# Grouped attention: probabilities divided before the transposes, value products with exchanged operands

## The chip, the cores and the metric

The kernel runs on one core of a Trainium2 chip. The metric is device time in microseconds (us) of one execution, the median over runs. A core has five engines that work side by side, each through its own queue in order: TensorE (PE; its weight loads are listed as PEld), VectorE (DVE), ScalarE (ACT), GpSimd (POOL) and SyncE (SP). They are kept in step by semaphores, which an instruction raises when it is done and for which another waits.

## The reference

Eight sublayers, each added to the residual x of shape (4, 256, 256): attention and feed-forward in turn, four times. The change touches two of the attentions, called l1x (grouped, causal, with rotated queries and keys) and l3x (grouped, over a context, with biases and a mask). Both have 16 query heads and 4 key heads of 128 columns. Cut to what matters:

```
q = rms_norm(x @ wq)                          # 16 heads of 128
k, v = rms_norm(keys), values                 # 4 heads, each for 4 query heads
scores = einsum('blhd,bmhd->bhlm', q, k) * scale + mask
probs = softmax(scores)
out = einsum('bhlm,bmhd->blhd', probs, v).reshape(B, L, 16 * 128)
x = x + out @ wo
```

Everything is f32. There are 512 keys in l3x; l1x has 512 context keys and the 256 of its own sequence with a causal mask, so that its first 128 queries see 640 and its second 128 see 768.

## The kernel before, in words

One function, `grouped_attention` (L351), builds both sublayers: `rope=True` is l1x and `rope=False` is l3x. Each of the four batches has a projection phase and a unit phase. In the projection phase, `project` (L729) makes keys, values and queries, which are normalised and transposed. In l1x ScalarE moves a projection out of PSUM (L639), in l3x VectorE does, since it adds the bias there (L474); the move of a value projection waits until the value products of the batch before are done.

A unit is one head for one tile of 128 queries: 32 units `u` a batch, `U`, and four units that share a key head and a tile form a group `n`, 8 a batch. The steps of a unit, with x = b * U + u the running number:

- `scores` (L770, TensorE): two (l3x) or five (l1x) instructions into one of two banks `ps_s`.
- `maximum` (L532, VectorE): the negated largest score; in l3x the scan also adds the mask and writes `masked`.
- exponential (L702, ScalarE): `probs`, one of two buffers, with the row sums `rsum`.
- `transpose_probs` (L790, TensorE): 4 to 6 transposes into `ps_t`. In l1x one buffer serves all units, so the transposes of a unit wait for the copy of the unit before (`lag` 1); in l3x there are two halves.
- `take_probsT` (L549, VectorE): the copy to `probsT`.
- `values` (L802, TensorE): with a transposed tile as the stationary operand and v as the moving one, summed over the key tiles into `ps_o[:, h, :]`, queries on the partitions.

Once a group, after its four units: `normalise_heads` (L559, VectorE) takes the reciprocals of four row sums and multiplies `ps_o` by them into `heads`; `transpose_heads` (L814, TensorE) makes four transposes into `ps_m`; ScalarE copies them to `headsT` (L709); `output` (L823, TensorE) multiplies with `wo`; `add_output` (L569, VectorE) adds to the residual.

No planner is at work: each engine's order is written out in its own `unit_step(b, u)`, which runs for u from 0 to U + 3. TensorE's has scores of u, transposes of u - 1, values of u - 2, and at its turns the heads and the output. The first two units' scores are issued at the end of the projection phase. Beside the last four steps of a batch (u from U to U + 3) run the first four steps of the next batch's projection phase. Beside l1x's units, the other engines also prepare the weights of the next sublayer (`ahead`).

Of the kernel before, what the change touches and what calls it, by code (L numbers as in the profile page):

```python
# [350 lines left out]
def grouped_attention(nc, w, resid, semaphores, shared_in, name, rope, biased, eps):  # L351


    with ExitStack() as ctx:
# [18 lines left out]
        if biased:  # L373
# [5 lines left out]
        probs, probsT = sb("probs", [P, 2, KT * P]), sb("probsT", [P, 2, KT, P])  # L379
        heads, headsT = sb("heads", [P, 2, REP, HD]), sb("headsT", [P, 2, REP, P])  # L380
# [17 lines left out]
         probsT_psum, probsT_ready, av_done, heads_ready, headsT_psum, headsT_ready, y_ready, y_added) = (  # L398
# [4 lines left out]
                "heads_ready", "headsT_psum", "headsT_ready", "y_ready", "y_added"))  # L403
# [38 lines left out]
        def _(dve):  # L442
# [116 lines left out]
            def normalise_heads(b, n):  # L559
                lo, hi = n * REP, (n + 1) * REP  # L560
                dve.wait_ge(av_done, b * U + hi)
                c = link(nc.vector.reciprocal(rinv[:, lo:hi], rsum[:, lo:hi]))
                dve.wait_ge(dve_chain, c)
                if b * NG + n >= 2:
                    dve.wait_ge(headsT_psum, b * NG + n - 1)
                nc.vector.tensor_tensor(heads[:, n % 2], ps_o[:],
                                        rinv[:, lo:hi].unsqueeze(2).broadcast_to([P, REP, HD]), ALU.mult).then_inc(heads_ready, 1)
# [10 lines left out]
            def unit_step(b, u):  # L578
                if u < U:
                    maximum(b, u)  # L580
                if 1 <= u <= U:
                    take_probsT(b, u - 1)
                if u >= 5 and (u - 5) % REP == 0 and (u - 5) // REP < NG:
                    normalise_heads(b, (u - 5) // REP)
                if u >= 7 and (u - 7) % REP == 0:
                    add_output(b, (u - 7) // REP)
# [47 lines left out]
        def _(act):  # L634
# [58 lines left out]

            def unit_step(b, u):
                if u < U:
# [3 lines left out]
                    if x >= 2:  # L699
                        act.wait_ge(probsT_psum, x - 1)  # L700
                    src = ps_s[:, u % 2, 0:keys(j)] if rope else masked[:, u % 2]
                    nc.scalar.activation(probs[:, u % 2, 0:keys(j)], src, ACT.Exp, bias=negmax[:, u:u + 1],  # L702
                                         scale=query_rs(u) if rope else -1.0, accum_out=rsum[:, u:u + 1]).then_inc(probs_ready, 1)
                if u >= 6 and (u - 6) % REP == 0:
                    n = b * NG + (u - 6) // REP
                    act.wait_ge(headsT_psum, n + 1)
                    if n >= 2:
                        act.wait_ge(y_ready, n - 1)
                    nc.scalar.copy(headsT[:, n % 2].rearrange("p h q -> p (h q)"), ps_m[:]).then_inc(headsT_ready, 1)  # L709
# [16 lines left out]
        def _(pe):  # L726
# [116 lines left out]
            def unit_step(b, u):  # L843
# [4 lines left out]
                if 2 <= u < U + 2:  # L848
                    values(b, u - 2)
# [1710 lines left out]
```

## Time and profile before

| what | value |
|---|---|
| median of 3 runs | 1977.59 us |
| lowest, highest | 1976.38, 1979.03 us |
| the profiled execution's own time | 1976.78 us |
| its span in the trace | 1975.0 us |
| mean granted TensorE clock | 0.969 of full speed |
| stretch of l1x in the span | about 262 to 918 us |
| stretch of l3x in the span | about 1300 to 1808 us |

The trace shows one profiled execution. Times in it are counted from the span's start. A matmul's duration overlaps that of its neighbours, since the array is pipelined, so what one costs is read from the distance of two starts. "[1.55 <-ACT l1x_probs L702]" behind a row says that the engine sat idle for 1.55 us before it and that this instruction ended the wait.

### The profile page before, as it was taken

The numbers are of one execution on the slowest core, as the hardware profiler recorded it, in microseconds if no ns is written. First come the engines' busy times: TensorE is split into PE (matmuls) and PEld (weight loads), VectorE is DVE, ScalarE is ACT, GpSimd is POOL, SyncE is SP. The second block draws the span as 40 slices with busy tenths as digits, with TensorE's granted clock in tenths as the row PEclk, the third lists the DMA queues.
The fourth block names the chain that finished last, engine by engine and source line by source line (L and its number), as shares of the span: only waits on it lengthen the run. The fifth ranks groups of instructions, "written<-read, shape, count | busy, mean of one in ns | idle before, by whom it ended". The sixth has DMA issues, their size and how long they took to land. (4 is left out here: it accounts for less than half of the span.)

```text
span 1975.0 us, 28694 instructions
## 1 busy us (share of the span) xinstructions
PE 1796.7 (91%) x10260; PEld 1230.2 (62%) x10260; DVE 1185.7 (60%) x2571; ACT 786.9 (40%) x1639; POOL 290.2 (15%) x308
## 2 busy tenths in 40 slices
PE   5899999999999999998688877599999999998998
PEld 3455556875885885785445554456757667576555
DVE  4533257657657665666777775876575665754422
ACT  2211154445336335434577565444343343432110
POOL 1022221003023022111101340800000000000212
PEclk9899999999999999999899998899999999998999
DMA  6043020000000000002200002130000000000210
GB/s 248 19 143 138 28 76 1 1 11 1 1 1 12 1 1 0 1 1 97 76 1 12 2 1 104 58 121 1 1 11 1 11 1 1 1 1 0 60 47 33
DMA packets 21771, 65.61 MB, mean 33 GB/s; under 512 B 2960, under 2 KB 6000, under 8 KB 19200
## 3 DMA queue, kind: packets, MB, share of 16 engines
q1 hardware_dynamic: 21632, 63.79, 9.1%
q8 instruction: 84, 1.38, 0.3%
q14 instruction: 55, 0.45, 0.1%
HBM read 62.43 MB, written 1.34 MB: 32 GB/s over the span
## 5 line engine op out<-in xcount | busy, mean ns | idle before, releaser
L702 ACT ACTIVATE l1x_probs<-l1x_ps_s,l1x_small 128x640 f32<-128x640 f32 (+1 forms) x128 | 119.9, 937 | 273.2 <-DVE l1x_small L541 273.2
L810 PE MATMUL l1x_ps_o<-l1x_v,l1x_probsT 128*128 128x128 f32 x1408 | 178.0, 275 | 0.0
L539 DVE TENSOR_REDUCE l1x_small<-l1x_ps_s 128x1 f32<-128x640 f32 (+1 forms) x128 | 114.0, 891 | 104.1 <-PE l1x_ps_s L787 103.8
L702 ACT ACTIVATE l3x_probs<-l3x_masked,l3x_small 128x512 f32<-128x512 f32 x128 | 92.5, 723 | 197.5 <-DVE l3x_small L546 197.5
L810 PEld LDWEIGHTS l1x_ps_o<-l1x_v,l1x_probsT 128*128 128x128 f32 x1408 | 167.4, 192 | 1.4 <-issue 1.4
L810 PE MATMUL l3x_ps_o<-l3x_v,l3x_probsT 128*128 128x128 f32 x1024 | 136.0, 276 | 0.0
L546 DVE CUSTOM_DVE_ANT_0 l3x_masked<-l3x_ps_s,weights 128x512 f32<-128x512 f32 x128 | 88.2, 691 | 79.1 <-PE l3x_ps_s L784 79.1
L784 PE MATMUL l1x_ps_s<-l1x_kT,l1x_qT 128*128 128x512 f32 x256 | 134.6, 608 | 0.0
L784 PE MATMUL l3x_ps_s<-l3x_kT,l3x_qT 128*128 128x512 f32 x256 | 131.0, 593 | 0.0
L810 PEld LDWEIGHTS l3x_ps_o<-l3x_v,l3x_probsT 128*128 128x128 f32 x1024 | 124.5, 192 | 1.6 <-issue 1.4
L1203 PE MATMUL l0f_ps_u<-l0f_xnT,weights 128*128 128x512 f32 (+1 forms) x272 | 124.0, 601 | 0.0
L1107 POOL TENSOR_TENSOR l3f_h<-l3f_h,l3f_gate 128x512 f32<-128x512 f32 x22 | 27.8, 1265 | 644.1 <-DMA l3f_gate<-l3f_gate_rows 545.6
L2138 ACT ACTIVATE l2x_probs<-l2x_masked,l2x_negmax 128x512 f32<-128x512 f32 x128 | 92.0, 721 | 72.0 <-DVE l2x_negmax L1980 71.8
L557 DVE COPY l1x_probsT<-l1x_ps_t 128x640 f32<-128x640 f32 (+1 forms) x128 | 112.8, 881 | 5.8 <-PE l1x_ps_t L799 5.5
L2264 PE MATMUL l2x_ps_t<-ident,l2x_probs 128*128 128x128 f32 x512 | 74.8, 284 | 36.1 <-ACT l2x_probsT L2144 32.7
L799 PEld LDWEIGHTS l3x_ps_t<-ident,l3x_probs 128*128 128x128 f32 x512 | 63.5, 140 | 70.7 <-issue 44.8
L799 PE MATMUL l1x_ps_t<-ident,l1x_probs 128*128 128x128 f32 x704 | 98.8, 274 | 6.2 <-ACT l1x_probs L702 6.2
L1203 PE MATMUL l3f_ps_u<-l3f_xnT,weights 128*128 128x512 f32 (+1 forms) x224 | 103.0, 606 | 0.0
L1980 DVE CUSTOM_DVE_ANT_0 l2x_masked<-l2x_ps_s,weights 128x512 f32<-128x512 f32 x128 | 84.5, 686 | 28.5 <-PE l2x_ps_s L2256 28.2
L2264 PEld LDWEIGHTS l2x_ps_t<-ident,l2x_probs 128*128 128x128 f32 x512 | 55.0, 141 | 73.2 <-ACT l2x_probs L2138 50.4
L557 DVE COPY l3x_probsT<-l3x_ps_t 128x512 f32<-128x512 f32 x128 | 87.8, 686 | 6.7 <-PE l3x_ps_t L799 6.7
L1063 DVE SCALAR_TENSOR_TENSOR l0f_h<-l0f_th,l0f_ps_u 128x512 f32<-128x512 f32 (+1 forms) x34 | 23.3, 687 | 112.8 <-ACT l0f_th L1137 112.8
(414 smaller groups left out, 3532.8 us busy)
## 6 DMA issues: line engine op xcount, KB each, us to landing
l0f_gate<-l0f_gate_rows SPq DMA_DIRECT2D x32, 256.0 KB
weights<-in_ctxT SPq DMA_DIRECT2D x10, 512.0 KB, 4.1
weights<-in_l0f_d SPq DMA_DIRECT2D x1, 2176.0 KB, 23.6
weights<-in_l0f_g SPq DMA_DIRECT2D x1, 2112.0 KB, 15.4
weights<-in_l0f_u SPq DMA_DIRECT2D x1, 2112.0 KB, 19.9
l0x_ctxT<-in_ctxT SPq DMA_DIRECT2D x4, 512.0 KB, 9.0
l0x_ctx<-in_ctx SPq DMA_DIRECT2D x4, 512.0 KB, 9.7
weights<-in_l1x_wq SPq DMA_DIRECT2D x1, 2048.0 KB, 8.0
```

Source lines behind the costliest of these rows:

```text
L539: c = link(nc.vector.tensor_reduce(negmax[:, u:u + 1], ps_s[:, u % 2, 0:keys(j)], AX_X, ALU.max, negate=True))
L546: nc.vector.tensor_tensor_reduce(masked[:, u % 2], ps_s[:, u % 2, 0:M], mask[:, j], -1.0, 3e38, ALU.add, ALU.min, negmax[:, u:u + 1]).then ...
L557: nc.vector.tensor_copy(probsT[:, u % 2, 0:n, :].rearrange("p k q -> p (k q)"), src).then_inc(probsT_ready, 1)
L702: nc.scalar.activation(probs[:, u % 2, 0:keys(j)], src, ACT.Exp, bias=negmax[:, u:u + 1], scale=query_rs(u) if rope else -1.0, accum_out=r ...
L784: last = nc.tensor.matmul(ps_s[:, u % 2, 0:M], lhs, kT[:, g, 0:M], start=True, stop=True)
L799: last = nc.tensor.transpose(ps_t[:, at + k * P:at + (k + 1) * P], probs[:, u % 2, k * P:(k + 1) * P], ident[:])
L810: last = nc.tensor.matmul(ps_o[:, h, :], probsT[:, u % 2, k, :], v[:, k, g * HD:(g + 1) * HD], start=(k == 0), stop=(k == n - 1))
L1107: nc.gpsimd.tensor_tensor(h[:, n % R, :], h[:, n % R, :], gate[:, i % GR, :], ALU.mult).then_inc(gated_ready, 1)
L1203: last = nc.tensor.matmul(ps_u[0:r, n % 2, half, :], wt[:, c, k * P:k * P + r], xnT[:, hf, c, :], start=(c == 0), stop=(c == C - 1))
L1980: nc.vector.tensor_tensor_reduce(masked[:, u % 4], ps_s[:, i], mask_all[:, b * TB + j], -1.0, 3e38, ALU.add, ALU.min, negmax[:, u:u + 1]). ...
L2138: nc.scalar.activation(probs[:, u % 3], masked[:, u % 4], ACT.Exp, bias=negmax[:, u:u + 1], scale=-1.0).then_inc(probs_ready, 1)
L2264: last = nc.tensor.transpose(ps_t[:, u % 2, k * P:(k + 1) * P], probs[:, u % 3, k * P:(k + 1) * P], ident[:])
```

## The change

ScalarE, in a new step `share`, multiplies each unit's `probs` in place by the reciprocal of its row sum, which VectorE takes unit by unit in a new step `invert_sum`. The tile that is transposed is then already divided. The value products take v as the stationary operand and the transposed probabilities as the moving one, so `ps_o` holds head columns on the partitions and queries along the row: the layout that `headsT` needs. `normalise_heads`, `transpose_heads` and the tile `heads` go; ScalarE's copy to `headsT` reads `ps_o`. `probs` has three buffers in place of two, and transposes, copies and values each come one step later.

```diff
@@ -376,8 +376,8 @@
         xnT = sb("xnT", [P, C, S])
         raw, squares = sb("raw", [P, 3, REP, HD]), sb("squares", [P, 2, REP, HD])
         unit, turned = sb("unit", [P, 2, REP, HD]), sb("turned", [P, 2, REP, HD]) if rope else None
-        probs, probsT = sb("probs", [P, 2, KT * P]), sb("probsT", [P, 2, KT, P])
-        heads, headsT = sb("heads", [P, 2, REP, HD]), sb("headsT", [P, 2, REP, P])
+        probs, probsT = sb("probs", [P, 3, KT * P]), sb("probsT", [P, 2, KT, P])
+        headsT = sb("headsT", [P, 2, REP, P])
         kT = sb("kT", [P, NKV, KT * P])
         v = sb("v", [P, KT, NKV * HD])
         qT = sb("qT", [P, TB, NH, P])
...
@@ -556,15 +556,9 @@
                 src = ps_t[:, 0:n * P] if rope else ps_t[:, u % 2 * 512:u % 2 * 512 + M]
                 nc.vector.tensor_copy(probsT[:, u % 2, 0:n, :].rearrange("p k q -> p (k q)"), src).then_inc(probsT_ready, 1)
 
-            def normalise_heads(b, n):
-                lo, hi = n * REP, (n + 1) * REP
-                dve.wait_ge(av_done, b * U + hi)
-                c = link(nc.vector.reciprocal(rinv[:, lo:hi], rsum[:, lo:hi]))
-                dve.wait_ge(dve_chain, c)
-                if b * NG + n >= 2:
-                    dve.wait_ge(headsT_psum, b * NG + n - 1)
-                nc.vector.tensor_tensor(heads[:, n % 2], ps_o[:],
-                                        rinv[:, lo:hi].unsqueeze(2).broadcast_to([P, REP, HD]), ALU.mult).then_inc(heads_ready, 1)
+            def invert_sum(b, u):
+                dve.wait_ge(probs_ready, b * U + u + 1)
+                nc.vector.reciprocal(rinv[:, u:u + 1], rsum[:, u:u + 1]).then_inc(rinv_ready, 1)
 
             def add_output(b, n):
                 dve.wait_ge(y_ready, b * NG + n + 1)
@@ -576,12 +570,12 @@
                 nc.vector.tensor_tensor(row, ps_m[:, 0:D], row, ALU.add).then_inc(y_added, 1)
 
             def unit_step(b, u):
+                if 1 <= u <= U:
+                    invert_sum(b, u - 1)
                 if u < U:
                     maximum(b, u)
-                if 1 <= u <= U:
-                    take_probsT(b, u - 1)
-                if u >= 5 and (u - 5) % REP == 0 and (u - 5) // REP < NG:
-                    normalise_heads(b, (u - 5) // REP)
+                if 2 <= u < U + 2:
+                    take_probsT(b, u - 2)
                 if u >= 7 and (u - 7) % REP == 0:
                     add_output(b, (u - 7) // REP)
 
@@ -691,22 +685,31 @@
                 if i - 3 in norm:
                     take_unitT(b, norm[i - 3])
 
+            def share(b, u):
+
+                x = b * U + u
+                value = probs[:, x % 3, 0:keys(tile(u)[1])]
+                act.wait_ge(rinv_ready, x + 1)
+                nc.scalar.activation(value, value, ACT.Copy, scale=rinv[:, u:u + 1]).then_inc(shares_ready, 1)
+
             def unit_step(b, u):
+                if 1 <= u <= U:
+                    share(b, u - 1)
                 if u < U:
                     g, j, h = tile(u)
                     x = b * U + u
                     act.wait_ge(max_ready, x + 1)
-                    if x >= 2:
-                        act.wait_ge(probsT_psum, x - 1)
+                    if x >= 3:
+                        act.wait_ge(probsT_psum, x - 2)
                     src = ps_s[:, u % 2, 0:keys(j)] if rope else masked[:, u % 2]
-                    nc.scalar.activation(probs[:, u % 2, 0:keys(j)], src, ACT.Exp, bias=negmax[:, u:u + 1],
+                    nc.scalar.activation(probs[:, x % 3, 0:keys(j)], src, ACT.Exp, bias=negmax[:, u:u + 1],
                                          scale=query_rs(u) if rope else -1.0, accum_out=rsum[:, u:u + 1]).then_inc(probs_ready, 1)
                 if u >= 6 and (u - 6) % REP == 0:
                     n = b * NG + (u - 6) // REP
-                    act.wait_ge(headsT_psum, n + 1)
+                    act.wait_ge(av_done, (n + 1) * REP)
                     if n >= 2:
                         act.wait_ge(y_ready, n - 1)
-                    nc.scalar.copy(headsT[:, n % 2].rearrange("p h q -> p (h q)"), ps_m[:]).then_inc(headsT_ready, 1)
+                    nc.scalar.copy(headsT[:, n % 2], ps_o[:]).then_inc(headsT_ready, 1)
 
             for b in range(B):
                 for i in range(LEAD if b else 0, NP + 3):
@@ -790,13 +793,13 @@
             def transpose_probs(b, u):
                 g, j, h = tile(u)
                 x = b * U + u
-                pe.wait_ge(probs_ready, x + 1)
+                pe.wait_ge(shares_ready, x + 1)
                 lag = 1 if rope else 2
                 if x >= lag:
                     pe.wait_ge(probsT_ready, x - lag + 1)
                 at = 0 if rope else u % 2 * 512
                 for k in range(keys(j) // P):
-                    last = nc.tensor.transpose(ps_t[:, at + k * P:at + (k + 1) * P], probs[:, u % 2, k * P:(k + 1) * P], ident[:])
+                    last = nc.tensor.transpose(ps_t[:, at + k * P:at + (k + 1) * P], probs[:, x % 3, k * P:(k + 1) * P], ident[:])
                 last.then_inc(probsT_psum, 1)
 
             def values(b, u):
@@ -804,24 +807,20 @@
                 x = b * U + u
                 pe.wait_ge(probsT_ready, x + 1)
                 if h == 0 and x >= REP:
-                    pe.wait_ge(heads_ready, x // REP)
+                    pe.wait_ge(headsT_ready, x // REP)
                 n = keys(j) // P
                 for k in range(n):
-                    last = nc.tensor.matmul(ps_o[:, h, :], probsT[:, u % 2, k, :], v[:, k, g * HD:(g + 1) * HD],
+                    last = nc.tensor.matmul(ps_o[:, h, :], v[:, k, g * HD:(g + 1) * HD], probsT[:, u % 2, k, :],
                                             start=(k == 0), stop=(k == n - 1))
                 last.then_inc(av_done, 1)
 
-            def transpose_heads(b, n):
+            def output(b, n):
                 x = b * NG + n
-                pe.wait_ge(heads_ready, x + 1)
+                pe.wait_ge(headsT_ready, x + 1)
                 if x:
                     pe.wait_ge(y_added, x)
-                for h in range(REP):
-                    last = nc.tensor.transpose(ps_m[:, h * P:(h + 1) * P], heads[:, n % 2, h, :], ident[:])
-                last.then_inc(headsT_psum, 1)
-
-            def output(b, n):
-                pe.wait_ge(headsT_ready, b * NG + n + 1)
+                if n == 0:
+                    pe.wait_ge(xnT_ready, b + 1)
                 if ahead and b * NG + n == SUM_AT:
                     ahead.total(pe, ps_m[:, D:D + 3 * PIECES])
                 g = n // TB
@@ -843,12 +842,10 @@
             def unit_step(b, u):
                 if 2 <= u < U:
                     scores(b, u)
-                if 1 <= u <= U:
-                    transpose_probs(b, u - 1)
                 if 2 <= u < U + 2:
-                    values(b, u - 2)
-                if u >= 6 and (u - 6) % REP == 0:
-                    transpose_heads(b, (u - 6) // REP)
+                    transpose_probs(b, u - 2)
+                if 3 <= u < U + 3:
+                    values(b, u - 3)
                 if u >= 7 and (u - 7) % REP == 0:
                     output(b, (u - 7) // REP)
 
```

## Rows read from the trace of the kernel before

**Rows 1.** The page, part 1: busy time, share of the span, instructions.

```profile
PE 1796.7 (91%) x10260; PEld 1230.2 (62%) x10260; DVE 1185.7 (60%) x2571; ACT 786.9 (40%) x1639; POOL 290.2 (15%) x308
```

**Rows 2.** Instructions of line L820, both layers: shortest, median and longest in ns.

```profile
L820 PE MATMUL l1x_ps_m<-ident,l1x_heads x128: 272/273/329, 327.4 to 915.3; 128*128 128x128 f32 x128
...
L820 PE MATMUL l3x_ps_m<-ident,l3x_heads x128: 272/273/331, 1352.3 to 1804.3; 128*128 128x128 f32 x128
```

**Rows 3.** Time line, l1x group: start us, duration us, engine, line, [idle before].

```profile
364.98 1.02 PE L784 MATMUL l1x_ps_s<-l1x_kT,l1x_qT 128*128 128x512 f32 x2
...
366.32 0.82 DVE L539 TENSOR_REDUCE l1x_small<-l1x_ps_s 128x1 f32<-128x640 f32 x1 [0.56 <-PE l1x_ps_s L787]
...
367.31 0.81 DVE L557 COPY l1x_probsT<-l1x_ps_t 128x640 f32<-128x640 f32 x1
367.43 0.88 ACT L702 ACTIVATE l1x_probs<-l1x_ps_s,l1x_small 128x640 f32<-128x640 f32 x1 [1.55 <-DVE l1x_small L541]
...
368.01 1.02 PE L784 MATMUL l1x_ps_s<-l1x_kT,l1x_qT 128*128 128x512 f32 x2
368.21 0.19 ACT L702 ACTIVATION_READ_ACCUMULATOR l1x_probs<-l1x_ps_s,l1x_small 128x1 f32 x1
...
370.81 0.60 PE L820 MATMUL l1x_ps_m<-ident,l1x_heads 128*128 128x128 f32 x4
...
371.25 1.02 PE L784 MATMUL l1x_ps_s<-l1x_kT,l1x_qT 128*128 128x512 f32 x2
```

**Rows 4.** Time line, two units of l3x.

```profile
1391.75 1.02 PE L784 MATMUL l3x_ps_s<-l3x_kT,l3x_qT 128*128 128x512 f32 x2
...
1392.81 0.69 DVE L546 CUSTOM_DVE_ANT_0 l3x_masked<-l3x_ps_s,weights 128x512 f32<-128x512 f32 x1 [0.89 <-PE l3x_ps_s L784]
...
1393.55 0.72 ACT L702 ACTIVATE l3x_probs<-l3x_masked,l3x_small 128x512 f32<-128x512 f32 x1 [1.38 <-DVE l3x_small L546]
...
1393.94 1.02 PE L784 MATMUL l3x_ps_s<-l3x_kT,l3x_qT 128*128 128x512 f32 x2
```

**Rows 5.** Time line, first unit of a batch in l1x.

```profile
474.97 0.20 ACT L702 ACTIVATION_READ_ACCUMULATOR l1x_probs<-l1x_ps_s,l1x_small 128x1 f32 x1
...
475.22 0.76 PE L799 MATMUL l1x_ps_t<-ident,l1x_probs 128*128 128x128 f32 x5 [1.55 <-ACT l1x_probs L702]
...
477.57 1.28 PE L810 MATMUL l1x_ps_o<-l1x_v,l1x_probsT 128*128 128x128 f32 x10
```

**Rows 6.** Time line, first unit of a batch in l3x.

```profile
1465.38 0.69 ACT L679 ACTIVATE l3x_qT<-l3x_ps_t,l3x_small 128x512 f32<-128x512 f32 x1 [0.39 <-PE l3x_ps_t L767]
...
1466.58 0.19 ACT L702 ACTIVATION_READ_ACCUMULATOR l3x_probs<-l3x_masked,l3x_small 128x1 f32 x1
...
1466.82 0.66 PE L799 MATMUL l3x_ps_t<-ident,l3x_probs 128*128 128x128 f32 x4 [1.48 <-ACT l3x_probs L702]
...
1468.61 1.06 PE L810 MATMUL l3x_ps_o<-l3x_v,l3x_probsT 128*128 128x128 f32 x8
```

**Rows 7.** Time line, end of the last batch in l1x.

```profile
913.91 0.18 DVE L562 RECIPROCAL l1x_small<-l1x_small 128x4 f32<-128x4 f32 x1 [1.72 <-PE l1x_ps_o L810]
...
915.57 0.58 ACT L709 COPY l1x_headsT<-l1x_ps_m 128x512 f32<-128x512 f32 x1 [6.40 <-PE l1x_ps_m L820]
...
916.20 2.00 PE L829 MATMUL l1x_ps_m<-weights,l1x_headsT 128*128 128x256 f32 x8 [0.68 <-ACT l1x_headsT L709]
```

**Rows 8.** Time line, end of the first batch in l3x.

```profile
1426.39 1.88 PE L746 MATMUL l3x_ps_s<-weights 128*128 128x512 f32 x4
...
1428.11 0.60 PE L820 MATMUL l3x_ps_m<-ident,l3x_heads 128*128 128x128 f32 x4
...
1428.31 0.69 DVE L481 TENSOR_TENSOR l3x_v<-l3x_ps_s,weights 128x512 f32<-128x512 f32 x1 [0.81 <-PE l3x_ps_s L746]
...
1430.80 2.00 PE L829 MATMUL l3x_ps_m<-weights,l3x_headsT 128*128 128x256 f32 x8 [0.38 <-ACT l3x_headsT L709]
```

**Rows 9.** Windows: length, busy us of PE, PEld, DVE, ACT, POOL; PEclk; DMA; GB/s.

```profile
468.20:471.60 3.40, 3.40 (x11) 2.29 (x12) 3.23 (x7) 1.22 (x4) 1.93 (x2) 0.50 0.02 5
...
1464.70:1468.10 3.40, 1.92 (x10) 1.24 (x11) 1.73 (x5) 2.38 (x6) 0.00 (x0) 1.00 0.00 0
```

More of the change, by code:

```diff
@@ L397, in grouped_attention @@
          log_ready, rs_ready, unit_ready, unitT_psum, unitT_ready, scores_ready, max_ready, probs_ready,
-         probsT_psum, probsT_ready, av_done, heads_ready, headsT_psum, headsT_ready, y_ready, y_added) = (
+         probsT_psum, probsT_ready, av_done, rinv_ready, shares_ready, headsT_ready, y_ready, y_added) = (
             sem(n) for n in (
@@ L402, in grouped_attention @@
                 "scores_ready", "max_ready", "probs_ready", "probsT_psum", "probsT_ready", "av_done",
-                "heads_ready", "headsT_psum", "headsT_ready", "y_ready", "y_added"))
+                "rinv_ready", "shares_ready", "headsT_ready", "y_ready", "y_added"))
         mv = shared_in["moments"]
```

## The prediction

> **What bounds the kernel now.** I read the page first, then the time line of one steady group in each of the two layers, then the time lines where a batch's first unit starts and where its last one ends. On the page the reader sees TensorE busy for 91% of the span and ScalarE for 40% [rows 1]. Busy TensorE alone proves nothing, since a pipelined matmul's duration covers that of its neighbours. The proof is the spacing. In layer l1x the score block of one unit starts at 364.98 and that of the next at 368.01, 3.03 us later [rows 3], and the blocks between follow each other without a gap. In l3x a unit takes 1393.94 - 1391.75 = 2.19 us [rows 4]. That is what the instructions themselves need: at 0.11 us spacing four transposes take 0.44 and eight value instructions 0.88, which leaves 0.86 for the scores. So inside the units the next thing TensorE waits for is itself, and VectorE and ScalarE have slack. That slack is the chain scan, exponential, transposes, which runs in the shadow of other units' products. The exceptions are the start of a batch, where TensorE waits 1.5 us for the first exponential [rows 5, 6], and the end of a layer, where it waits for the division of the heads [rows 7].
>
> **Removed: the transposes of the heads.** There are 128 such instructions in l1x and the same number in l3x [rows 2]. A group of four holds the engine from 370.81 to 371.25, 0.44 us [rows 3]. 64 groups x 0.44 = 28.2 us, in the engine that bounds, with nothing to take their place. The row's median duration is 273 ns each, four of which would be 1.09 us, but they overlap, so I price by the spacing. The Trainium skill, TensorE: Matmul & The Clock Gate, section Part 4: PE-mode transpose, gives about 275 ns for one transpose in a kernel; the trace agrees with that as a duration (273 ns). Taken as the cost, it would make this term 256 x 0.275 = 70 us, an estimate from that page, and the forecast about 1915.
>
> **Value products with operands exchanged.** Both operands are 128x128 f32, so number, shape and passes stay: 0 us. If the load of v as the stationary operand were slower than that of the probabilities, it would show in every unit. The nearest row is the output product, which already loads f32 tiles of activations against a moving weight; I see no cause for a difference. Cover: the loads run beside the products.
>
> **VectorE.** It loses, per group of four, a reciprocal (0.18, [rows 7]) and the 128x512 product, and gains four reciprocals of one column. These do not occur in the trace; from below it is near nothing, from above 0.18 as for four columns. I take 0.18, with 0.05 us from the end of the exponential to the reader (474.97 + 0.20 = 475.17 to TensorE's 475.22, [rows 5]) and 0.03 to the next instruction: 0.26 in all. The load is hidden. Its place in the queue is the matter: each reciprocal stands ahead of the next unit's scan and waits for the exponential just before it. So a closed loop appears: scan, exponential, reciprocal, scan. Its length in l1x: 367.43 - 366.32 = 1.11 from scan to exponential, 368.21 + 0.19 - 367.43 = 0.97 for the exponential with its sum, 0.26: 2.34 us against TensorE's 3.03 [rows 3]. In l3x: 0.74 [rows 4], 0.72 + 0.09 for the exponential, 0.26: 1.81 us against 2.19. Hidden in both, by 0.7 and 0.4 us a unit; if that cover were gone, the excess would be paid by 128 units a layer.
>
> **ScalarE.** 256 passes that scale the probabilities in place. None is in the trace. From below, a 128x512 copy without a per-row factor takes 0.58 [rows 7]; from above, the exponential of the same tile, 0.72 in l3x [rows 4] and 0.88 at 640 columns in l1x [rows 3]. I take the upper ones, because they too read a per-row operand. ScalarE then has 0.81 + 0.72 + 0.58/4 = 1.7 us a unit in l3x, where TensorE has 2.19 plus the output's share, so this is hidden as well. Queued behind the scaling stands the next exponential, but that waits anyway for the scan, which runs beside the scaling (0.74 against 0.72). The transposes of a unit come one step later than before, so they ask for the scaled tile more than 1 us after it is there.
>
> **Copy of the products to headsT.** The same copy as before, from another bank. Behind it on TensorE stands the next group's first value product, a unit's scores and transposes later (0.86 + 0.44 in l3x against 0.2 + 0.58): hidden. It is shown uncovered at the end of a layer. There the stretch from the reciprocal's start, 913.91, to the output, 916.20, is 2.29 us; in its place stands the copy, 0.58 + 0.05. Saved 1.66, of which 0.44 is counted above: 1.2 a layer, **2.4 us** together.
>
> **Start of a batch: a longer fill.** Here nothing covers the loop. In l1x the first exponential ends at 475.17, and the first value product starts at 477.57, with no gap between [rows 5]. In the changed order: reciprocal to 475.43, scan 1.11 to 476.54, second exponential 0.97 to 477.51, its reciprocal 0.26 to 477.77, third scan (0.99 to the start of the copy, [rows 3]) to 478.76, and only then the copy of the first transposes, 0.81, to 479.57. The second transposes, which share one buffer, need that copy: 5 x 0.11 = 0.55, so the first value product starts at about 480.15. By then TensorE has done one score block more than before: a unit's 3.03 less its five transposes and twelve value instructions, 3.03 - 17 x 0.11 = 1.16. Lost: 480.15 - 477.57 - 1.16 = 1.4 us a batch. In l3x: first exponential ends 1466.58 + 0.19 = 1466.77 [rows 6], reciprocal 1467.03, scaling 0.72 to 1467.75 beside the scan (0.74 to 1467.77), second exponential 0.81 to 1468.58, reciprocal 1468.84, third scan and copy 2 x 0.69 (both 128x512 passes, as the one in [rows 8]) to 1470.22 against 1468.61, less the 0.86 of one score block: 0.75. The query's last move, which ends at 1465.38 + 0.69, holds the third scores until then but not longer. Four batches each: 5.6 + 3.0 = **8.6 us** given back. From below this is nothing, if the fill hides; I keep that end for the range.
>
> **End of a batch in l3x.** The last value products now come after the next batch's second projection, and VectorE's move of that projection waits for them, ahead of the variance which ScalarE's copy of the heads stands behind. From the start of that move to the output it is 1430.80 - 1428.31 = 2.49 us, plus 0.20 from the matmul's end (1428.11) [rows 8]. One projection, 1428.11 - 1426.39 = 1.72, covers it: wait 0.97. Before, the wait was 1430.80 - 1428.11 - 0.44 - 1.72 = 0.53. Three such ends: **1.3 us**. In l1x ScalarE moves that projection and the variance doesn't wait: 0.
>
> **Sum.** -28.2 - 2.4 + 8.6 + 1.3 = -20.7. The profiled execution took 1976.78 (span 1975.0), so 1956.1; the median of the runs shown is 0.8 higher, which gives **1957 us**, 1.0% less. Its own range is 1951 to 1963.
>
> **Rivals.** (a) The fill costs nothing, because the copies and scans interleave better than I queue them: -28.2 - 2.4 + 1.3 = -29.3, 1948. Against it: the queue orders are fixed in the code. (b) The clock. In l1x the stretch 468.20 to 471.60 ran at 0.50, the lower of the two levels, 1.2 GHz, after TensorE had mostly idled; in l3x it stayed at 1.00 over 1464.70 to 1468.10 though TensorE idled there too [rows 9]. The longer fill adds idle time in just these places. One more such stretch in each of eight batches, all of it work that counts, costs 8 x 3.4/2 = 13.6: 1970. The rows of l3x speak against it. The Trainium skill, the same page, section Part 1: The HAM clock gate, states that idling sends the engine back to half rate; by that rule the time would be this rival's, and the rows of l1x agree with it. (c) Slower: the loop becomes the bound in l3x. If the scan did not run beside the scaling, the line would be 1.81 + 0.72 + (0.58 + 0.05)/4 = 2.69 us a unit against TensorE's 2.19 + 1.74/4 = 2.62 with the output (four products of twice the width, 16 x 0.11): still only 128 x 0.07 = 9 us, 1966. If each of its four handovers also took the 0.20 that the one from TensorE takes [rows 8], it would be 3.29: 128 x 0.67 = 86 us, 2043. It decides against the change from about 2.62 + 20.7/128 = 2.78 a unit, nearly 1 us above the loop that I count. (d) TensorE isn't the bound and nothing moves: 1977.6. The spacing in [rows 3, 4] speaks against it.
>
> **Numbers.** Forecast 0.66, (a) 0.10, (b) 0.12, (c) slower 0.07, (d) 0.05. This kernel's runs lie within 0.13% of each other, so 0.2% is about what can be told from no change. The range takes in (a) and (b), 1947 to 1970, and leaves out (c) and (d), 0.12. Faster 0.88, same 0.05, slower 0.07.
>
> **What would show it.** Right: no transposes of heads; 2.19 and 3.03 between units unchanged; the first value product of a batch about 2.6 (l1x) and 1.6 us (l3x) later behind the first exponential; the reciprocal in front of the scan waiting for ScalarE there; wait before the output about 1 us at l3x batch ends. Wrong: unit spacing above these numbers, with TensorE's transposes waiting for the scaling; or more stretches at 0.50 of the clock at batch starts.

## The result, and the profile after

The changed kernel takes 1951.53 us (median of four runs, 1951.16 to 1952.54) against 1976.99 for the kernel before (1974.32 to 1979.03): ratio 0.9871, interval 0.9859 to 0.9883. That is 25.5 us less; the forecast was 20.7 less, and its range, 1947 to 1970, held the time.

The page of the kernel after, part 1, answers to [rows 1]:

```profile
PE 1766.4 (91%) x9993; PEld 1198.1 (61%) x10004; DVE 1167.4 (60%) x2699; ACT 979.7 (50%) x1895; POOL 290.7 (15%) x308
```

ScalarE rose from 40% to 50%, by 256 instructions, and TensorE lost the transposes of [rows 2]; its share stayed at 91%. The shares say nothing of the gain, the layers do. Each length below is the last end less the first start of a layer's TensorE instructions in the time line, in us. l0x to l3x are the attentions (the change is in l1x and l3x alone), l0f to l3f the feed-forwards.

| | l0x | l0f | l1x | l1f | l2x | l2f | l3x | l3f |
|---|---|---|---|---|---|---|---|---|
| before | 47.72 | 192.82 | 656.40 | 47.52 | 243.11 | 81.85 | 508.36 | 157.92 |
| after | 49.97 | 193.04 | 646.43 | 47.49 | 239.61 | 81.89 | 495.88 | 157.27 |
| difference | +2.25 | +0.22 | -9.97 | -0.03 | -3.50 | +0.04 | -12.48 | -0.65 |

Two of the differences belong to the change: l1x -9.97 (forecast -14.1 - 1.2 + 5.6 = -9.7) and l3x -12.48 (-14.1 - 1.2 + 3.0 + 1.3 = -11.0). In a second profile of each kernel (below) they are -12.99 and -11.56. The third, -3.50 in l2x, stands in a layer that the diff doesn't touch. l0x waits for the first inputs and moves between 47.7 and 51.1 in the profiles below, whatever the kernel.

**Steady units.** Time line of the kernel after, two units of l3x (start us, duration us, engine, line):

```profile
1378.02 1.02 PE L787 MATMUL l3x_ps_s<-l3x_kT,l3x_qT 128*128 128x512 f32 x2
...
1378.67 0.72 ACT L693 ACTIVATE l3x_probs<-l3x_probs,l3x_small 128x512 f32<-128x512 f32 x1 [0.23 <-DVE l3x_small L561]
...
1379.09 0.69 DVE L546 CUSTOM_DVE_ANT_0 l3x_masked<-l3x_ps_s,weights 128x512 f32<-128x512 f32 x1 [0.45 <-PE l3x_ps_s L787]
...
1379.82 0.73 ACT L705 ACTIVATE l3x_probs<-l3x_masked,l3x_small 128x512 f32<-128x512 f32 x1 [0.42 <-DVE l3x_small L546]
...
1380.21 1.02 PE L787 MATMUL l3x_ps_s<-l3x_kT,l3x_qT 128*128 128x512 f32 x2
```

The score blocks stand 1380.21 - 1378.02 = 2.19 apart, as in [rows 4]. The scan (L546) waits 0.45 us for the scores and not for the reciprocal ahead of it: the loop has that much room. In l1x:

```profile
484.31 1.02 PE L787 MATMUL l1x_ps_s<-l1x_kT,l1x_qT 128*128 128x512 f32 x2
...
486.21 1.28 PE L813 MATMUL l1x_ps_o<-l1x_probsT,l1x_v 128*128 128x128 f32 x10
487.33 1.02 PE L787 MATMUL l1x_ps_s<-l1x_kT,l1x_qT 128*128 128x512 f32 x2
```

3.02 apart, against 3.03 in [rows 3]. The two units don't hold quite the same instructions (here two of the scores' are wider and there are two value products fewer), so the products alone are the better measure. Ten of them hold TensorE for 487.33 - 486.21 = 1.12 us. In the kernel before, twelve held it up to 368.01 [rows 3], 1.34 us:

```profile
366.67 1.50 PE L810 MATMUL l1x_ps_o<-l1x_v,l1x_probsT 128*128 128x128 f32 x12
```

That is 0.112 each, before and after. So exchanging the operands cost nothing, and the division found its place beside TensorE.

**Start of a batch.** Time line of the kernel after in l1x, which answers to [rows 5]:

```profile
475.19 0.20 ACT L705 ACTIVATION_READ_ACCUMULATOR l1x_probs<-l1x_ps_s,l1x_small 128x1 f32 x1
475.42 0.16 DVE L561 RECIPROCAL l1x_small<-l1x_small 128x1 f32<-128x1 f32 x1 [1.26 <-ACT l1x_probs L705]
...
476.59 0.89 ACT L705 ACTIVATE l1x_probs<-l1x_ps_s,l1x_small 128x640 f32<-128x640 f32 x1
...
477.68 0.81 DVE L539 TENSOR_REDUCE l1x_small<-l1x_ps_s 128x1 f32<-128x640 f32 x1
...
478.65 0.81 DVE L557 COPY l1x_probsT<-l1x_ps_t 128x640 f32<-128x640 f32 x1
...
478.76 0.89 ACT L705 ACTIVATE l1x_probs<-l1x_ps_s,l1x_small 128x640 f32<-128x640 f32 x1
...
479.61 0.73 PE L802 MATMUL l1x_ps_t<-ident,l1x_probs 128*128 128x128 f32 x5 [0.59 <-DVE l1x_probsT L557]
...
480.18 1.28 PE L813 MATMUL l1x_ps_o<-l1x_probsT,l1x_v 128*128 128x128 f32 x10
```

The reciprocal waits for the exponential, and the copy of the first transposes (478.65) stands behind the third scan (477.68), as forecast. The first value product comes 480.18 - 475.39 = 4.79 after the first exponential's end, against 2.40: 2.39 later (forecast 2.6). One turn of the loop is 478.76 - 476.59 = 2.17 (forecast 2.34). And in l3x, which answers to [rows 6]:

```profile
1452.83 0.19 ACT L705 ACTIVATION_READ_ACCUMULATOR l3x_probs<-l3x_masked,l3x_small 128x1 f32 x1
...
1453.05 0.16 DVE L561 RECIPROCAL l3x_small<-l3x_small 128x1 f32<-128x1 f32 x1 [1.56 <-ACT l3x_probs L705]
1453.17 0.69 DVE L546 CUSTOM_DVE_ANT_0 l3x_masked<-l3x_ps_s,weights 128x512 f32<-128x512 f32 x1
...
1453.91 0.72 ACT L705 ACTIVATE l3x_probs<-l3x_masked,l3x_small 128x512 f32<-128x512 f32 x1
...
1455.61 0.72 ACT L705 ACTIVATE l3x_probs<-l3x_masked,l3x_small 128x512 f32<-128x512 f32 x1
...
1456.23 1.16 PE L813 MATMUL l3x_ps_o<-l3x_probsT,l3x_v 128*128 128x128 f32 x8
```

3.21 after the first exponential's end, against 1.84: 1.37 later (forecast 1.6). The loop takes 1.70 (forecast 1.81), since the scan starts 0.12 after the reciprocal does: the hand-over that I took at 0.26 is 1453.17 - 1453.02 = 0.15.

**End of a batch.** Time line of the kernel after in l3x, which answers to [rows 8]:

```profile
1414.31 1.88 PE L749 MATMUL l3x_ps_s<-weights 128*128 128x512 f32 x4
1414.59 0.69 DVE L481 TENSOR_TENSOR l3x_v<-l3x_ps_s,weights 128x512 f32<-128x512 f32 x1 [2.72 <-PE l3x_ps_o L813]
...
1416.46 0.57 ACT L712 COPY l3x_headsT<-l3x_ps_o 128x512 f32<-128x512 f32 x1
...
1417.08 2.00 PE L828 MATMUL l3x_ps_m<-weights,l3x_headsT 128*128 128x256 f32 x8 [0.89 <-ACT l3x_headsT L712]
```

The copy of the heads starts 2.15 us after the products are done, behind the variance. The output comes 1417.08 - 1414.31 = 2.77 after the products, of which the projection covers 1.72: wait 1.05 (forecast 0.97). At the end of l1x, which answers to [rows 7], only the copy is left, 908.60 - 907.96 = 0.64 (forecast 0.63):

```profile
907.96 0.59 ACT L712 COPY l1x_headsT<-l1x_ps_o 128x512 f32<-128x512 f32 x1 [3.86 <-PE l1x_ps_o L813]
908.60 1.60 PEld L828 LDWEIGHTS l1x_ps_m<-weights,l1x_headsT 128*128 128x128 f32 x8 [0.87 <-ACT l1x_headsT L712]
```

**Clock.** Windows of the kernel after at the starts of the last three batches of l1x; [rows 9] had 0.50 at the first of them (columns as there):

```profile
468.20:471.60 3.40, 2.36 (x14) 1.65 (x15) 3.24 (x6) 1.43 (x4) 1.93 (x2) 1.00 0.02 5
629.40:632.80 3.40, 2.31 (x14) 1.60 (x15) 3.26 (x6) 1.49 (x4) 1.93 (x2) 1.00 0.00 0
791.30:794.70 3.40, 3.40 (x13) 2.15 (x12) 3.23 (x7) 1.22 (x6) 1.66 (x2) 0.55 0.00 0
```

Before, all three ran at the lower level (0.50 in each); after, one does. VectorE is busy for 3.23 of 3.40 us at either level, which suggests that here the clock is mostly not what the work waits for; the second experiment measures it. The Trainium skill, TensorE: Matmul & The Clock Gate, section Part 1: The HAM clock gate, has idling send the engine back to half rate. The trace doesn't settle that: in the 4.00 us ahead of the first of these places TensorE was busy for 1.78 us in either kernel, and the rate fell before and stayed after.

### The profile page after: what moved, and what is told of

Its sections match the earlier page's. It is cut to its first block and busy times, and to the rows that moved or that the text cites. A ratio compares the mean times of both kernels' runs of the same rounds, so it can differ in the third digit from the quotient of the medians.

```text
span 1950.8 us, 28495 instructions
## 1 busy us (share of the span) xinstructions
PE 1766.4 (91%) x9993; PEld 1198.1 (61%) x10004; DVE 1167.4 (60%) x2699; ACT 979.7 (50%) x1895; POOL 290.7 (15%) x308
## 3 DMA queue, kind: packets, MB, share of 16 engines
q8 instruction: 82, 1.34, 0.3%
HBM read 62.43 MB, written 1.34 MB: 33 GB/s over the span
## 5 line engine op out<-in xcount | busy, mean ns | idle before, releaser
L813 PE MATMUL l1x_ps_o<-l1x_probsT,l1x_v 128*128 128x128 f32 x1408 | 178.0, 275 | 0.0
L813 PEld LDWEIGHTS l1x_ps_o<-l1x_probsT,l1x_v 128*128 128x128 f32 x1408 | 167.5, 192 | 1.4 <-issue 1.4
L693 ACT ACTIVATE l1x_probs<-l1x_probs,l1x_small 128x640 f32<-128x640 f32 (+1 forms) x128 | 113.0, 883 | 70.1 <-DVE l1x_small L561 70.1
L813 PE MATMUL l3x_ps_o<-l3x_probsT,l3x_v 128*128 128x128 f32 x1024 | 135.6, 275 | 0.0
L693 ACT ACTIVATE l3x_probs<-l3x_probs,l3x_small 128x512 f32<-128x512 f32 x128 | 92.6, 723 | 74.7 <-DVE l3x_small L561 74.7
L813 PEld LDWEIGHTS l3x_ps_o<-l3x_probsT,l3x_v 128*128 128x128 f32 x1024 | 124.6, 192 | 1.9 <-issue 1.4
L546 DVE CUSTOM_DVE_ANT_0 l3x_masked<-l3x_ps_s,weights 128x512 f32<-128x512 f32 x128 | 88.5, 691 | 45.3 <-PE l3x_ps_s L787 45.3
```

The lines of the kernel that those rows point to most:

```text
L546: nc.vector.tensor_tensor_reduce(masked[:, u % 2], ps_s[:, u % 2, 0:M], mask[:, j], -1.0, 3e38, ALU.add, ALU.min, negmax[:, u:u + 1]).then ...
L693: nc.scalar.activation(value, value, ACT.Copy, scale=rinv[:, u:u + 1]).then_inc(shares_ready, 1)
L813: last = nc.tensor.matmul(ps_o[:, h, :], v[:, k, g * HD:(g + 1) * HD], probsT[:, u % 2, k, :], start=(k == 0), stop=(k == n - 1))
```

## The experiments

My theory: the heads' transposes give 28.2 us, the layer ends 2.4, and the queue orders at the batch starts (VectorE and ScalarE) and at the batch ends (ScalarE) give a part back. Rivals: the gain comes from other work that left (VectorE's divisions, the clock), or ScalarE is now the bound. Ratios are to the kernel before, with their interval.

### The transposes put back

Four transposes of the identity go into each group's output bank before the output overwrites it; the output is unchanged.

```
                 if n == 0:
                     pe.wait_ge(xnT_ready, b + 1)
+                for h in range(REP):
+                    nc.tensor.transpose(ps_m[:, h * P:(h + 1) * P], ident[:], ident[:])
```

> Four transposes of the identity into ps_m are put back ahead of each group's output; what they write is overwritten and nothing else changes. Theory (the gain is the room that the heads' transposes took on TensorE, priced by their spacing): 64 groups x 0.44 = 28 us come back, 1951.5 to about 1979.7, the time of the kernel before. Rival one (the gain came from the waits and from VectorE's division going away): 1952 to 1960. Rival two (a transpose costs its duration of 0.273 us): 256 x 0.273 = 70 us, about 2021.

1979.36 us, ratio 1.0009 (0.9996 to 1.0022). Against 0.9871 that is 27.3 us on 1977, where 28.2 were expected: with the transposes back nothing of the gain is left. By layer l1x is 16.9 longer and l3x 13.8, where 14.1 were expected in each. Of l1x's 16.9 us, 3.2 lie ahead of the layer's first exponential, in a stretch where 5.8 us ran at the lower clock and none did in the changed kernel. The 13.7 behind it and l3x's 13.8 make 27.5 for the transposes, close to the 27.3 of the medians.

### The scan ahead of the reciprocal, in a batch's second unit

```
             def unit_step(b, u):            # VectorE; ScalarE's share() likewise
-                if 1 <= u <= U:
+                if 1 <= u <= U and u != 1:
                     invert_sum(b, u - 1)
                 if u < U:
                     maximum(b, u)
+                if u == 1:
+                    invert_sum(b, 0)
```

> At the second unit of each batch alone, VectorE scans before it takes the first unit's reciprocal, and ScalarE takes the second exponential before it scales the first unit. Theory (the longer fill comes from the reciprocal standing ahead of the scan): in l1x the first value product comes about 0.9 us earlier behind the first exponential, in l3x nothing is won, since there the scaling then comes later by as much; together 4 x 0.9 = 3.6 us, about 1948. Rival (the fill is long because one more stage and a copy behind the third scan stand in the line, whatever the order): no change, 1951.5 within 1.

1949.36 us, 0.9862 (0.9848 to 0.9877): 2.2 less than the changed kernel, where 3.6 were expected, and the two intervals overlap. Time line of this kernel in l1x:

```profile
474.99 0.20 ACT L707 ACTIVATION_READ_ACCUMULATOR l1x_probs<-l1x_ps_s,l1x_small 128x1 f32 x1
475.09 0.88 ACT L707 ACTIVATE l1x_probs<-l1x_ps_s,l1x_small 128x640 f32<-128x640 f32 x1
...
479.27 0.94 PE L817 MATMUL l1x_ps_o<-l1x_probsT,l1x_v 128*128 128x128 f32 x7
```

The second exponential now follows the first at once, and the first value product comes 479.27 - 475.19 = 4.08 after the first exponential, against 4.79: 0.71 a batch. Yet l1x shrank by only 0.8 in all, not 4 x 0.71 = 2.8. The time was lost ahead of the first unit. From the layer's first TensorE instruction to the end of its first exponential this kernel takes 51.83 us and the changed one 49.74: 2.1 more. From there to the layer's end it takes 593.78 against 596.68: 2.9 less, as the order promised. The mixed version, the last below, has the same code in l1x. Windows at the same place of l1x's start and at the third batch's start, of this kernel and then of the mixed one:

```profile
263.95:267.35 3.40, 3.40 (x6) 1.34 (x5) 2.63 (x10) 1.52 (x4) 0.00 (x0) 0.50 0.55 164
629.40:632.80 3.40, 3.40 (x11) 2.19 (x11) 3.18 (x6) 1.51 (x6) 1.37 (x2) 0.53 0.00 0
```

```profile
266.70:270.10 3.40, 3.40 (x9) 1.52 (x8) 2.66 (x11) 2.49 (x7) 0.00 (x0) 1.00 0.57 169
629.80:633.20 3.40, 2.57 (x14) 1.59 (x13) 3.23 (x7) 1.24 (x6) 1.65 (x2) 1.00 0.00 0
```

The mixed version's first stretch takes 49.75 us, as in the changed kernel: one stretch of 3.4 us at the lower level there goes with 2.1 us. Behind it the mixed version takes 593.72, as long as this kernel, though two of its batch starts run at the lower level and all four of this one: at l1x's batch starts the lower level cost nothing.

### The copy of the heads ahead of the variance, at l3x batch ends

```
                 for u in range(U, U + LEAD):        # ScalarE
-                    unit_step(b, u)
+                    if not (biased and u == U + 2):
+                        unit_step(b, u)
+                    if biased and u == U + 1:
+                        unit_step(b, U + 2)
                     if b + 1 < B:
                         project_step(b + 1, u - U)
```

> In l3x alone, at the end of a batch, ScalarE copies the last group's products to headsT before it takes the next batch's first logarithm and exponential of the variance, instead of after. Theory (the output there waits about 1.05 us for ScalarE's queue, which waits for VectorE's move and variance): the wait goes at three batch ends, about 3.1 us, 1948.4. Rival (what is won at the end is lost in the projection phase, which VectorE paces): no change, 1951.5 within 1.

1946.89 us, 0.985 (0.9833 to 0.9868). l3x is 3.45 shorter, 1.15 for each of three ends. The median gained 4.6; in the profiled execution the rest is mostly l0x, 1.5 shorter, which moves whatever the kernel. The time line of this kernel:

```profile
1412.41 1.88 PE L752 MATMUL l3x_ps_s<-weights 128*128 128x512 f32 x4
1412.61 0.58 ACT L712 COPY l3x_headsT<-l3x_ps_o 128x512 f32<-128x512 f32 x1 [2.58 <-PE l3x_ps_o L816]
...
1414.13 1.90 PE L831 MATMUL l3x_ps_m<-weights,l3x_headsT 128*128 128x256 f32 x8
```

The copy starts 0.20 after the products' end, the output 1.72 after it, directly behind the projection: the wait of 1.05 is gone. So it was a matter of ScalarE's order.

### Each scaling done twice

An extra pass of ScalarE writes the scaled tile to a place that nobody reads, ahead of the real one; the output is unchanged.

```
+                nc.scalar.activation(spare[:, 0:keys(tile(u)[1])], value, ACT.Copy, scale=rinv[:, u:u + 1])
                 nc.scalar.activation(value, value, ACT.Copy, scale=rinv[:, u:u + 1]).then_inc(shares_ready, 1)
```

> ScalarE scales each unit's probabilities twice, once into a spare tile that nobody reads. Theory (ScalarE and the loop scan, exponential, reciprocal have slack inside the units): the line exponential, reciprocal, two passes is 2.5 us in l3x against 2.62 a unit with the output, and 2.9 in l1x against 3.4, so the units hardly slow; the fills grow by about 1 us each and some groups of l3x by a few tenths: 5 to 16 us more, about 1960. Rival (ScalarE or the loop already sets the pace of the units): each added pass is paid, 128 x 0.63 + 128 x 0.79 = 182 us, about 2130.

1966.42 us, 0.9945 (0.9928 to 0.9962): 14.9 more than the changed kernel. l3x is 11.4 longer, l1x 5.6. Up to the layers' first exponentials, ahead of any scaling, l1x is 3.2 longer and l3x 1.7 shorter, with more of the lower clock in l1x and less in l3x; so the passes themselves cost about 13.1 and 2.4. ScalarE in the time line of this kernel, l3x:

```profile
1384.77 0.72 ACT L694 ACTIVATE l3x_spare<-l3x_probs,l3x_small 128x512 f32<-128x512 f32 x1 [1.64 <-DVE l3x_small L562]
1385.39 0.71 ACT L695 ACTIVATE l3x_probs<-l3x_probs,l3x_small 128x512 f32<-128x512 f32 x1
1386.01 0.71 ACT L707 ACTIVATE l3x_probs<-l3x_masked,l3x_small 128x512 f32<-128x512 f32 x1
1386.62 0.19 ACT L707 ACTIVATION_READ_ACCUMULATOR l3x_probs<-l3x_masked,l3x_small 128x1 f32 x1
1387.04 0.72 ACT L694 ACTIVATE l3x_spare<-l3x_probs,l3x_small 128x512 f32<-128x512 f32 x1 [0.23 <-DVE l3x_small L562]
```

One unit takes 1387.04 - 1384.77 = 2.27, and ScalarE's only idle time in it is the 0.23 for the reciprocal: with two passes it is the bound in l3x, just above TensorE's 2.19. A pass adds 0.62, so with one ScalarE needs 1.65 a unit (with a quarter of the copy 1.8), and 0.4 is its room in the changed kernel. Had ScalarE been the bound already, 256 more passes would have cost all their time, 2130 us as the rival had it. That rival is out.

### Both orders together

The edits of the second and third experiment in one kernel.

> The two changes of order of the runs e2 and e3 together: the second unit's scan and exponential ahead of the first unit's reciprocal and scaling, and in l3x the copy of the heads ahead of the next batch's logarithm. Theory (they act at different places, the starts of the l1x batches and the ends of the l3x batches): 4 x 0.9 + 3 x 1.1 = 6.9 us off the changed kernel, about 1944.6. Rival (what the one wins the other would have won, or a later queue takes it back): about 1947, the better of the two alone.

1944.79 us, 0.9833 (0.9818 to 0.9848): the gains of the two orders add, as expected (1944.6). In the traces l3x is 4.0 shorter than after, and l1x from its first exponential on 2.9 shorter; the start of l1x ran at the lower level, as in the second experiment.

### The kernels before and after, run again

No edit; this looks at l2x.

> The kernel before, unchanged, for a second profile. Theory (layer l2x, whose code the change leaves alone, was 3.5 us longer before because two more stretches of 3.4 us at half clock fell into it, and these come and go with the execution): its length on TensorE lies somewhere from 239.6 to 243.1 us and goes with the number of such stretches, while l1x stays at 656 and l3x at 508 within 1. Rival (l2x is longer before for a reason in the kernel): 243.1 again with the same stretches.

> The changed kernel, unchanged, for a second profile. Theory: l1x 646 and l3x 496 on TensorE within 1 or 2, by the stretches at half clock at the batch starts; l2x from 239.6 to 243.1 with the number of its stretches. Rival: l2x 239.6 again with the same two stretches.

1977.61 and 1950.69 us. l2x was 243.22 and 239.60, as the first time (243.11 and 239.61), so my theory that its difference comes and goes with the execution fell. What the two traces of before share is a pause of VectorE. The time line of the kernel before, run again:

```profile
1150.64 0.18 DVE L113 BATCH_NORM_AGGREGATE moments<-stats 128x2 f32<-128x6 f32 x1
1151.12 0.69 DVE L1980 CUSTOM_DVE_ANT_0 l2x_masked<-l2x_ps_s,weights 128x512 f32<-128x512 f32 x1 [0.29 <-issue]
```

The scan waits 0.29 us, up to 1151.12, for nothing that the profile knows. The DMA view of 1151.0 to 1152.4 has one transfer of instructions:

```profile
q14 instruction: 1, 0.01, 1.7%
```

It begins at about 1151.75, 0.6 us after the pause is over, in both traces of before, so the record doesn't show the scan waiting for it. Two stretches behind the pause, in the windows of that kernel:

```profile
1153.80:1157.20 3.40, 3.40 (x39) 2.31 (x39) 1.14 (x3) 2.06 (x4) 2.92 (x4) 0.51 0.02 5
1181.20:1184.60 3.40, 3.40 (x41) 1.72 (x40) 0.72 (x3) 1.57 (x5) 0.00 (x0) 0.50 0.01 2
```

In the kernel after there is no pause there, and these two stretches run at 1.00. 6.8 us at half rate do the work of 3.4 at the full one, so 3.4 us are lost, close to the difference of 3.5.

### The kernel before, with VectorE's program shifted

If VectorE's pause comes from where its program lies, then the kernel before with as many VectorE instructions ahead of l2x as the kernel after has (1478 in place of 1444) should lose it. 34 instructions that set one column are added in l1x; the output is unchanged.

```
+                if rope and U <= x < 2 * U + 2:
+                    nc.vector.memset(pad[:], 1.0)
                 dve.wait_ge(scores_ready, x + 1)
```

> The kernel before with 34 more VectorE instructions, each 128x1, one a unit in the second batch of l1x and two in the third, where VectorE has slack; nobody reads what they write. By count VectorE's program ahead of l2x is then as long as in the changed kernel. Theory (in the kernel before, VectorE stalls 0.3 us for its program at one scan in l2x, just where a load of instructions lands, and this tips two stretches of TensorE to half clock; where the program is cut decides): l2x falls from 243.1 to about 239.6 and the whole to about 1973.5. Rival (l2x is longer before for another reason, such as when l2x starts): l2x 243 and 1977 again.

l2x was 239.71. The same scan starts without a pause, and the two stretches run at full rate; time line and windows of this kernel:

```profile
1153.05 0.18 DVE L113 BATCH_NORM_AGGREGATE moments<-stats 128x2 f32<-128x6 f32 x1
1153.16 0.69 DVE L1983 CUSTOM_DVE_ANT_0 l2x_masked<-l2x_ps_s,weights 128x512 f32<-128x512 f32 x1
```

```profile
1156.20:1159.60 3.40, 3.40 (x47) 2.53 (x48) 1.00 (x4) 1.71 (x4) 3.08 (x3) 1.00 0.02 5
1183.60:1187.00 3.40, 2.28 (x20) 1.69 (x16) 3.09 (x10) 1.82 (x3) 0.00 (x0) 1.00 0.00 0
```

The whole was 1977.16 us, 0.9989 (0.9979 to 0.9999), 1.6 less and not 3.5: in the profiled execution l1x was 660.41, 4.0 longer than in the first profile of before, and 3.2 of that lie ahead of its first exponential, with 5.8 us more at the lower clock. So the 3.5 us of l2x come with VectorE's program ahead of it, and a kernel without the changed attention loses them too; in the total l1x can hide them.

The number of instructions alone doesn't settle l2x, though. The kernels with the transposes put back and with each scaling done twice have the changed kernel's 1478 instructions and no such pause, yet their l2x took 241.62 and 240.66, with 4.8 and 7.1 us more at the lower level, mostly at other places. What sets those is open.

### VectorE scales instead of ScalarE

From the third experiment's kernel; `share` leaves ScalarE and moves to VectorE, behind the scan.

```
+            def share(b, u):                                   # VectorE
+                x = b * U + u
+                dve.wait_ge(probs_ready, x + 1)
+                nc.vector.reciprocal(rinv[:, u:u + 1], rsum[:, u:u + 1]).then_inc(rinv_ready, 1)
+                dve.wait_ge(rinv_ready, x + 1)
+                value = probs[:, x % 3, 0:keys(tile(u)[1])]
+                nc.vector.tensor_scalar(value, value, rinv[:, u:u + 1], None, ALU.mult).then_inc(shares_ready, 1)
...
                 if u < U:
                     maximum(b, u)
+                if 1 <= u <= U:
+                    share(b, u - 1)
```

> VectorE scales the probabilities, behind its scan of the next unit, and ScalarE no longer does; with the copy order of e3. Theory (the loop scan, exponential, reciprocal is the fill's cost and this order breaks it; a pass over 512 columns in SBUF takes VectorE about 0.4 to 0.7 us, so VectorE has 2.0 to 2.3 us a unit in l3x against 2.62 with the output): fills shorter by 0.5 in l1x and 0.6 in l3x, ends as in e3: 1951.5 - 2.0 - 2.4 - 3.3 = about 1944. Rival (VectorE becomes the pace of l3x's units, since scan, scaling and copy are then on one engine): 128 x 0.1 to 0.2 more, 1956 to 1970.

1946.61 us, 0.9843 (0.9827 to 0.9859): no gain over both orders together, and 2.6 above the 1944 that was expected. l3x is the shortest yet, 489.83, but l1x is 647.46, from its first exponential on 3.9 longer than with both orders. The time line of this kernel, l3x and then l1x:

```profile
1379.88 0.49 DVE L565 TENSOR_SCALAR l3x_probs<-l3x_probs,l3x_small 128x512 f32<-128x512 f32 x1
...
476.19 0.82 DVE L557 COPY l1x_probsT<-l1x_ps_t 128x640 f32<-128x640 f32 x1
...
477.15 0.73 PE L800 MATMUL l1x_ps_t<-ident,l1x_probs 128*128 128x128 f32 x5 [0.96 <-DVE l1x_probsT L557]
```

The scaling takes 0.49 us on VectorE against ScalarE's 0.72. The Trainium skill, ScalarE: Activation LUTs, section Rules for kernel authors, says to leave plain multiplications to VectorE; by duration the trace agrees, but the place decides. In l3x two buffers of transposes leave VectorE room. In l1x, where they share one buffer, the copy stands behind scan and scaling, and at the start of a batch TensorE waits 0.96 for it.

### Each layer its own

l1x with both orders and ScalarE's scaling, l3x with VectorE's.

```
             def invert_sum(b, u):
...
+                if not rope:
+                    x = b * U + u
+                    dve.wait_ge(rinv_ready, x + 1)
+                    value = probs[:, x % 3, 0:M]
+                    nc.vector.tensor_scalar(value, value, rinv[:, u:u + 1], None, ALU.mult).then_inc(shares_ready, 1)
```

> For l1x as e5 (ScalarE scales, second scan first), for l3x as e8 (VectorE scales behind the scan), with the copy order of e3. Theory (each layer keeps its better order, l1x 645.6 of e5 and l3x 489.8 of e8): 2.0 us under e5, about 1942.8. Rival (the layers after them take it back by their stretches at half clock, as l2x did by 1.2 us in e8): 1944 to 1946.

1943.46 us, 0.9821 (0.9806 to 0.9837): 1.3 less than both orders together, with intervals that overlap; 1942.8 was expected. l3x is 489.83, 2.0 shorter than with both orders, as expected. l1x is 643.47, 2.2 shorter, but that isn't the kernel's: the code there is the same, and its start ran at full rate this time.

## Why the prediction was right

**Transposes, -28.2.** Right: put back, they take 27.3 by the medians and 27.5 by the traces, 0.107 us each. Pricing by spacing held. The 275 ns that the Trainium skill gives for one (TensorE: Matmul & The Clock Gate, section Part 4: PE-mode transpose) are its duration; as a cost they would have made it an estimated 70 us, and the runs don't bear that out.

**Exchanged operands, 0.** Right: 2.19 between units of l3x as before, and 0.112 a product in l1x as before.

**ScalarE and the loop hidden.** Right, with 0.4 us of room in l3x. The scaling takes 0.72 at 512 columns, as taken.

**Layer ends, -2.4.** Right: 0.64 in place of 2.29 at the end of l1x, and 0.64 at the end of l3x too. This is read from the traces; no experiment took it apart.

**Fill, +8.6.** The mechanism was right, the size too high: less one score block (1.16, 0.86) the loss is 4.79 - 2.40 - 1.16 = 1.23 a batch in l1x and 3.21 - 1.84 - 0.86 = 0.51 in l3x, 7.0 in all. The reciprocal's hand-over was the mis-sized number, 0.15 where I took 0.26, at every turn of the loop.

**l3x batch ends, +1.3.** Right: 3 x (1.05 - 0.53) = 1.6.

**What was missing.** With the measured terms the sum is -27.5 - 2.4 + 7.0 + 1.6 = -21.3. l1x and l3x together changed by -22.45; 0.9 of that is a part of l3x's end that ran at the lower clock in the first profile of before and not in the second. So the mechanism of the forecast accounts for these two layers to within about 1 us. Another 3.5 came from l2x, through VectorE's program; no row of before that I used spoke of it, and that it made the kernel faster and not slower was luck. Without it the time would have been about 1955, near the 1957 forecast. The last 0.7 to the medians' -25.5 stays open: l1x of the unchanged kernel alone was 656.40 and 659.36 in two profiles, and 2.1 of that is the lower level at its start.

No rival came true. The fill isn't free (a). The lower level came less often in l1x, 6.8 us against 13.7 in the first profiles, and not more (b); that rival's price, 1.7 a stretch at a batch start, was wrong besides, since at those of l1x it cost nothing. ScalarE needed a second pass to become the bound (c), and the time moved (d).

## What to carry to other kernels

Work taken from the engine that bounds is worth its spacing, not its durations; what is given back stands where a queue runs empty, at starts and ends of batches, and is found by walking each engine's queue order there. The same walk says which order to try next: two small swaps were worth 6.7 us here. When a layer gains less than its time lines say, compare its start and the rest apart, since the clock at the start differs between executions and kernels. When an untouched layer changes its time, compare its idle times that nothing explains before giving the difference to the edit.

## What was unexpected of the hardware

A pause of 0.29 us on VectorE that no wait explains was followed by two stretches of 3.4 us in which TensorE was granted the lower level, and l2x took 3.5 us more. It was in both traces of the kernel before and gone with 34 more instructions on VectorE, and the two stretches with it. Why the number of instructions decides, and how the pause leads to the stretches, isn't shown: the transfer of instructions beside it begins after it, and about a dozen like transfers in l2x go without a pause.

The same level costs differently by place. A stretch of 3.4 us at 0.50 went with 2.1 us at the start of l1x (51.83 against 49.74) and 1.7 at the start of l3x (41.03 against 39.33, the fourth experiment), but with nothing at l1x's batch starts (593.78 against 593.72), where VectorE is busy for nearly the whole stretch. The same order of work was followed by the lower level in one kernel and not in another (0.53 against 1.00 at the third batch's start, above). What decides whether the level falls stays open.
